# An attention and mixture-of-experts layer on one core: filler matmuls at the start, a third of the expert tiles turned by DMA, weight maxima in halves, and one load moved ahead

## The chip, the cores and the metric

The kernel runs on one core of a Trainium2 chip. The core has a matrix engine (TensorE, PE in the profile), VectorE (DVE), ScalarE (ACT), GpSimd (POOL) and SyncE (SP, which here only issues DMAs); data lie in HBM, in the on-chip memory of 128 partitions (SBUF), and matmul results in eight accumulation banks (PSUM). The metric is the device time of one execution in microseconds (us), as the median of several executions. Lower is better.

## The reference, cut to what matters

```python
x = hidden_states                      # (4, 512, 512) f32: 2048 tokens of width 512
xn = (x - mean) / sqrt(var + 1e-5)     # over the last axis
# attention: 32 query heads, 8 key/value heads, head size 128, causal
q, k, v = xn @ w_q, xn @ w_k, xn @ w_v
scores = einsum('bqhgd,bkhd->bhgqk', q, k) * 128 ** -0.5
attn = softmax(where(causal, scores, -inf)) @ v
# experts: 8 of them, the best 2 per token
logits = xn @ W_gate + b_gate
_, top_idx = top_k(logits, 2)
y_all = relu(einsum('bsd,edh->bseh', xn, W_e) + b_e)
y = take_along_axis(y_all, top_idx)    # 2 of the 8
out = x + attn @ w_o + y.mean(axis=2)
```

## The kernel before, in words

Every f32 matrix product is made of three f16 products. An operand is split into a high f16 half and a low f16 half that holds what is left; `products` (L1298) multiplies high by high, high by low and low by high into one bank. So a product with four blocks of the contracted axis is 12 matmuls of 512 columns.

The five engines run five instruction streams that are written out by hand, one block each, and meet at semaphores. Nothing is reordered by a planner: the order on an engine is the order of the code, and an instruction that waits holds up all that stands behind it on its engine. SP's stream issues nearly all DMAs, so a transfer can also be late because SP is still issuing another, or is waiting.

There are four stages.

1. Start. x is loaded, normalised and split (`xs`), turned by TensorE with an identity matrix (`turn_x`, L1340) and copied into `xt`. Weights get a power-of-two scale: VectorE takes the largest absolute value of each weight matrix per partition, and TensorE takes it across partitions with two small operations, `spread_turn` (L1306) and `spread_all` (L1312), between which VectorE works.
2. Keys, values and gate. 64 fills (`fill_kv`, L1318) of 12 matmuls; fill 0 is the first projection, fill 1 comes behind the small `spread_turn(FOR_K0)`.
3. Experts. The (token, expert) pairs are sorted into 39 tiles of 128 rows, each of one expert. POOL gathers the rows of tile i from the tensor `xrows` (L575); TensorE turns them with eight 128x128 transposes into a PSUM bank (`slot_rows`, L1383), ACT copies that to `xgT` (`copy_xg`, L725), TensorE makes the tile's product (`expert_product`, L1437), VectorE scales it and adds the bias (`expert_out`, L1130), ACT applies relu (`relu`, L768), and SP stores it to `yrows` (L446). Gathered rows, turned rows and results have three buffers each. On TensorE the order is product(i), slot_rows(i + 2), product(i + 1), and so on. In this stage the weights of the first attention group are loaded and scaled too.
4. Attention. 32 iterations (key/value head, batch) of four query tiles: 128 steps m. The loops of the engines run over n, and in one pass of n TensorE does the scores of step n + 2 (`fill_scores`), a query projection (`fill_q`), the value product of step n - 1 (`fill_o`), and the output product of step n - 3 (`fill_out`). VectorE masks the scores of n + 2 with their row maxima (`mask_rows`), ACT takes the exponentials, both split the probabilities of n + 1 and n + 2, and SP turns those of step n + 1 by DMA (`transpose_p`, L452), one transfer per step. Tile i of a step has i + 1 blocks of keys; the last iteration takes the tiles in the order 2, 3, 1, 0. `fill_o` needs the turned probabilities, and in the first step of an iteration also the stacked values that SP's `load_stack` (L427, five DMAs) brings.

Eight groups (one per key/value head, 16 steps each) have query and output weights of their own. They are loaded into one staging buffer of 128x2048 f32 in four DMAs (two in each of two steps), then `group_max` (L1142) takes the maximum of all 2048 columns on VectorE at the end of steps 3 and 11 of the 16, for the next group.

## Time and profile before

| | |
|---|---|
| median of 3 runs (lowest, highest) | 1373.35 us (1373.14, 1375.26) |
| the profiled execution | 1373.35 us |
| its span in the profile | 1371.5 us |
| TensorE busy | 1339.4 us, 98% |
| VectorE busy | 1028.5 us, 75% |
| ScalarE busy | 861.3 us, 63% |
| GpSimd busy | 342.0 us, 25% |

An engine's busy time is the time in which it had an instruction of its own under way; waits and DMA issues aren't in it. The profiled execution took 1373.35 us, of which the span of the profile is 1371.5 us: 1.85 us lie around it. Times below are counted from the start of the span. By the stretches of the trace TensorE was idle for 14.5 us in the first 24 us, for 2.4 us between 200 and 216.6 us (the first expert tiles), for 8.5 us between 320 and 1340 us (attention), and for 5.5 us from 1340 to 1371 us.

### The profile page before, as it was taken

To read this page: it belongs to the slowest core of one execution; us is meant where nothing else is said; L and a number is where in the kernel's file an instruction comes from. 1 tells how busy PE (TensorE), PEld (TensorE's weight loads), DVE (VectorE), ACT (ScalarE), POOL (GpSimd) and SP (SyncE) were. 2 spreads that over 40 slices of the span, in tenths; PEclk is the share of its full clock that TensorE was granted. 3 is DMA by queue.
4 is the path that set the end of the run, shared out by engine and by line. 5 is a ranking of instruction groups with operands and counts; after the bars stand their busy time and mean duration, and the time that the engine had idled before them with its cause. 6 is when DMAs were issued, how large, how long until landed. Compare 5 with 4: busy or idle time off the path is not lost.

```text
span 1371.5 us, 23474 instructions
## 1 busy us (share of the span) xinstructions
PE 1339.4 (98%) x7847; PEld 689.1 (50%) x7847; DVE 1028.5 (75%) x3038; ACT 861.3 (63%) x2063; POOL 342.0 (25%) x307
## 2 busy tenths in 40 slices
PE   5999999999999999999999999999999999999998
PEld 2554444554454555555555555455555555555544
DVE  7678743333889878888789897879778787877774
ACT  5562535554776767676766667676767676767663
POOL 2155612331042503151314232232303030303000
PEclk9999999999999999999999999999999999999999
DMA  6895256652667666676767675747565656655657
GB/s 225 274 291 185 95 157 211 203 175 67 139 130 146 138 119 138 126 160 119 149 106 157 125 162 100 153 100 160 107 146 114 116 115 124 129 114 105 115 110 206
DMA packets 428118, 199.22 MB, mean 145 GB/s; under 512 B 369184, under 2 KB 385568, under 8 KB 427872
## 3 DMA queue, kind: packets, MB, share of 16 engines
q1 hardware_dynamic: 422320, 179.11, 56.8%
q0 software_dynamic: 5680, 18.62, 5.1%
q8 instruction: 65, 1.06, 0.3%
q14 instruction: 53, 0.43, 0.1%
HBM read 78.40 MB, written 35.39 MB: 83 GB/s over the span
## 4 chain that ended last, share of the span: by engine, by line
PE 85%; DVE 11%; DMA 1%; ACT 1%; issue 1%; SPq 1%; DVEq 0%
PE gen L1302 29%; PE sco L1302 22%; PE outb L1302 14%; PE att L1515 12%; PE sco L1331 4%; DVE low_half L1247 3%; DVE high_half L1207 2%; PE gen L1331 1%; DVE cmax L1144 1%; DVE acc L1238 1%; PE att L1391 1%; DVE low_half L1225 1%; ACT high_half L807 1%; DVE low_half L1220 1%; DMA yrows<-high_half 1%
## 5 line engine op out<-in xcount | busy, mean ns | idle before, releaser
L807 ACT ACTIVATE high_half<-high_half,negmax,score_scale 128x160 f32<-128x160 f32 (+15 forms) x512 | 307.3, 601 | 193.1 <-DVE negmax L1213 193.0
L1207 DVE CUSTOM_DVE_ANT_0 high_half<-sco,causal 128x160 f32<-128x160 f32 (+15 forms) x512 | 197.7, 437 | 163.0 <-PE sco L1302 162.4
L835 ACT ACTIVATE low_half<-high_half,rinv 128x160 f16<-128x160 f32 (+15 forms) x512 | 224.7, 510 | 97.5 <-DVE rinv L1267 96.5
L1247 DVE SCALAR_TENSOR_TENSOR low_half<-high_half,rinv,low_half 128x32 f16<-128x32 f32 (+12 forms) x608 | 275.5, 516 | 0.0
L1302 PE MATMUL gen<-xt,high_half 128*128 128x512 f16 x1116 | 255.9, 379 | 0.0
L534 POOL TENSOR_SCALAR high_half<-high_half,cscale 128x512 f32<-128x512 f32 x64 | 100.3, 1567 | 554.5 <-ACT high_half L779 282.0
L1302 PE MATMUL gen<-high_half,low_half 128*128 128x512 f16 x1020 | 233.9, 379 | 0.0
L1515 PE MATMUL att<-low_half,high_half 128*128 128x512 f16 (+2 forms) x1344 | 210.2, 304 | 2.7 <-DMA high_half<-vrows 2.7
L1302 PE MATMUL sco<-high_half,low_half 128*128 128x32 f16 (+15 forms) x1536 | 201.8, 279 | 7.3 <-DVE rowmax L1207 7.2
L1515 PEld LDWEIGHTS att<-low_half,high_half 128*128 128x128 f16 x1344 | 126.5, 98 | 106.0 <-issue 4.4
L1302 PEld LDWEIGHTS gen<-xt,high_half 128*128 128x128 f16 x1116 | 108.1, 98 | 118.8
L1302 PEld LDWEIGHTS sco<-high_half,low_half 128*128 128x128 f16 x1536 | 120.9, 97 | 81.8 <-DVE rowmax L1207 15.8
L1302 PEld LDWEIGHTS gen<-high_half,low_half 128*128 128x128 f16 x1020 | 96.3, 98 | 100.6
L1302 PE MATMUL outb<-high_half,low_half 128*128 128x512 f16 x516 | 118.4, 379 | 1.2 <-DVE low_half L1220 1.2
L1302 PE MATMUL outb<-xt,high_half 128*128 128x512 f16 x516 | 118.4, 379 | 0.0
L1302 PE MATMUL sco<-low_half,high_half 128*128 x468 | 107.2, 379 | 0.7 <-issue 0.7
L821 ACT ACTIVATE low_half<-att 128x512 f16<-128x512 f32 x128 | 75.4, 589 | 37.7 <-PE att L1515 36.3
L807 ACT ACTIVATION_READ_ACCUMULATOR high_half<-high_half,negmax,score_scale 128x1 f32 x512 | 95.5, 187 | 0.0
L1225 DVE TENSOR_TENSOR low_half<-att,low_half 128x512 f16<-128x512 f32 x128 | 87.0, 680 | 5.5 <-ACT low_half L821 5.5
L1137 DVE SCALAR_TENSOR_TENSOR high_half<-sco,cundo,high_half 128x512 f32<-128x512 f32 x39 | 29.3, 751 | 76.5 <-PE sco L1302 72.3
L1302 PEld LDWEIGHTS outb<-xt,high_half 128*128 128x128 f16 x516 | 50.1, 98 | 55.0
L537 POOL TENSOR_TENSOR high_half<-high_half 128x512 f16<-128x512 f32 x64 | 75.1, 1174 | 5.3
(155 smaller groups left out, 1415.8 us busy)
## 6 DMA issues: line engine op xcount, KB each, us to landing
yrows<-high_half SPq DMA_DIRECT2D x39, 256.0 KB, 2.8
vrows<-high_half SPq DMA_DIRECT2D x32, 256.0 KB, 3.3
krows<-high_half SPq DMA_DIRECT2D x32, 256.0 KB, 2.2
high_half<-in_L_attn_w_q_dram SPq DMA_DIRECT2D x32, 256.0 KB, 3.4
high_half<-krows SPq DMA_DIRECT2D x32, 256.0 KB, 3.1
high_half<-vrows SPq DMA_DIRECT2D x32, 256.0 KB, 3.4
high_half<-in_L_attn_w_o_dram SPq DMA_DIRECT2D x32, 256.0 KB, 3.5
low_half<-in_L_ffn_W_e_dram SPq DMA_DIRECT2D x6, 1024.0 KB, 8.0
```

The lines of the kernel that those rows point to most:

```text
L534: pool.tensor_scalar(src, src, cscale[:, col:col + 1], None, ALU.mult).then_inc(pool_chain, 1)
L537: pool.tensor_tensor(low, src, high, ALU.subtract).then_inc(ready, 1)
L807: last = act.activation(row, row, ACT.Exp, bias=negmax[:, i, c:c + 1], scale=score_scale[:, (it // B) % 2:(it // B) % 2 + 1], accum_out=ro ...
L821: act.activation(oT[:, m % QT, HI].rearrange("p r (c q) -> p c r q", c=CT), att[m % 2][:, :].rearrange("p (c r q) -> p c r q", c=CT, r=R), ...
L835: last = act.activation(ps_split[i][:, HI, c, 0:w], pr[i][:, at:at + w], ACT.Copy, scale=rinv[:, i, c:c + 1])
L1137: dve.scalar_tensor_tensor(out=y[:, i % RING, :], in0=ybank[i % RING][:, :], scalar=cundo[:, bass.ds(e + WE[0], 1)], in1=be[:, bass.ds(e, ...
L1207: ins = dve.tensor_tensor_reduce(pr[i][:, a:a + w], sco[score_bank(f)][:, at:at + w], causal[:, S - w:S], 1.0, LOWEST, ALU.add, ALU.max, r ...
L1225: dve.tensor_tensor(oT[:, m % QT, LO].rearrange("p r (c q) -> p c r q", c=CT), att[m % 2][:, :].rearrange("p (c r q) -> p c r q", c=CT, r= ...
L1247: return dve.scalar_tensor_tensor(out=dst, in0=pr[i][:, at + src:at + src + n], scalar=rinv[:, i, c:c + 1], in1=p[:, HI, c, src:src + n], ...
L1302: ins = pe.matmul(dst, stat(a), mov(b), start=(i == 0 and m == 0), stop=(i == n - 1 and m == len(PARTS) - 1))
L1331: ins = pe.matmul(bank[:, :], xt[:, x, k, t0:t0 + P], wv[half][:, k, y, :], start=(k == 0 and m == 0), stop=(k == KT - 1 and m == len(PART ...
L1515: ins = pe.matmul(bank[:, c0 * P:c1 * P], v, p, start=(n == 0), stop=(n >= len(passes) - 4), skip_group_check=True)
```

## The change

It has five pieces.

- TensorE runs 20 filler matmuls of 512 columns (`keep_busy`) ahead of its first work, and 3, 2, 2 and 4 more between the pieces of work that follow, up to the first projection. They write a bank that is filled later anyway.
- Expert tiles 5, 8, 11, ... 38 (12 of the 39) are turned by a DMA transpose that SP issues, from the gathered rows straight into `xgT`. Their eight TensorE transposes and their ACT copy fall away. Gathered and turned rows have four buffers instead of three; the third and fourth are for the tiles with i % 3 == 2, by turns.
- The stores of the expert results move from SP to ACT, behind each relu, and ACT waits for its own relu before it issues one. The load of the first output weights is issued in the turn of tile 17 on SP rather than behind the store of tile 15.
- `group_max` works in two halves of 1024 columns. In attention the first half stands at the end of the step before, the second half and a joining maximum stand where the whole one stood. Each half has a semaphore of its own.
- The stacked values of the last iteration are loaded before the DMA transpose of step 124, where they were loaded behind it.

```diff
@@ buffers and slots
-        xgT = hi_part(16384, 3072).rearrange("p (r s k c) -> p r s k c", r=RING, s=2, k=KT)
-        xg = hi_part(20480, 3072).rearrange("p (r n) -> p r n", r=RING)
+        xgT = hi_part(16384, 4096).rearrange("p (r s k c) -> p r s k c", r=4, s=2, k=KT)
+        xg = hi_part(20480, 4096).rearrange("p (r n) -> p r n", r=4)
+        def by_dma(i):
+            return i % 3 == 2 and i > 2
+        def tile_slot(i):
+            return 2 + i // 3 % 2 if i % 3 == 2 else i % 3
+        def use_of_slot(i):
+            return i // 6 if i % 3 == 2 else i // 3
+        def turned_before(i):
+            return i - i // 3 + (i > 2)
+        def dma_turned_before(i):
+            return use_of_slot(i) - (tile_slot(i) == 2)
@@ SP, experts
-            for i in range(NS):
-                sp.wait_ge(relu_done, i + 1)
-                sp.dma_start(yrows[i * P:(i + 1) * P, :], y[:, i % RING, :]).then_inc(y_stored[i % RING], 16)
-                if i == 15:
+            for i in range(5, NS, 3):
+                slot = tile_slot(i)
+                sp.wait_ge(xg_loaded[slot], 16 * (use_of_slot(i) + 1))
+                if use_of_slot(i):
+                    sp.wait_ge(y_filled, i - 5)
+                sp.dma_start(xgT[:, slot].rearrange("p s k c -> p (s k) c"), xg[:, slot],
+                             transpose=True).then_inc(xgT_turned[slot - 2], 16)
+                if i == 17:
@@ SP, attention
+                if n // QT + 1 == NIT - 1 and n % QT == 3:
+                    sp.wait_ge(o_filled, n - 3)
+                    load_stack(NIT - 1)
                 if is_step(n + 1):
                     transpose_p(n + 1)
-                if n % QT == 3 and n > 3 and n // QT + 1 < NIT:
+                if n % QT == 3 and n > 3 and n // QT + 1 < NIT - 1:
@@ POOL, the gather of tile i
-                if i >= RING:
-                    pool.wait_ge(xg_filled, i - RING + 1)
+                if use_of_slot(i) and by_dma(i) and dma_turned_before(i):
+                    pool.wait_ge(xgT_turned[tile_slot(i) - 2], 16 * dma_turned_before(i))
+                elif i == 8:
+                    pool.wait_ge(xg_filled, 3)
+                elif use_of_slot(i):
+                    pool.wait_ge(xg_filled, turned_before(i - 2))
@@ ACT, experts
             def relu(i):
                 act.wait_ge(y_out, i + 1)
                 act.activation(y[:, i % RING, :], y[:, i % RING, :], ACT.Relu, scale=0.5).then_inc(relu_done, 1)
+                act.wait_ge(relu_done, i + 1)
+                act.dma_start(yrows[i * P:(i + 1) * P, :], y[:, i % RING, :]).then_inc(y_stored[i % RING], 16)
...
-                if i + 2 < NS:
+                if i + 2 < NS and not by_dma(i + 2):
                     copy_xg(i + 2)
@@ DVE, weight maxima
-            def group_max(g, col, turn):
-                dve.wait_ge(group_loaded, 16 * R * (2 * g + turn + 1))
-                link(dve.tensor_reduce(cmax[:, col:col + 1], stage_w, AX_X, ALU.max, apply_absolute_value=True))
+            def group_max(g, col, turn, half):
+                dve.wait_ge(group_loaded[half], 16 * (R // 2) * (2 * g + turn + 1))
+                ins = dve.tensor_reduce(half_max[:, half:half + 1], stage_w[:, half * 1024:(half + 1) * 1024], AX_X,
+                                        ALU.max, apply_absolute_value=True)
+                if half:
+                    link(ins)
+                    link(dve.tensor_tensor(cmax[:, col:col + 1], half_max[:, 0:1], half_max[:, 1:2], ALU.max))
...
+                if at == Q_MAX - 1:
+                    group_max(g, WQ[g], 0, 0)
+                if at == O_MAX - 1:
+                    group_max(g, WO[g], 1, 0)
                 if at == Q_MAX:
-                    group_max(g, WQ[g], 0)
+                    group_max(g, WQ[g], 0, 1)
@@ TensorE, start
+            def keep_busy(n):
+                for _ in range(n):
+                    pe.matmul(kvb[KVB - 1][:, :], ident[:, :], ident[:, :].unsqueeze(1).broadcast_to([P, 4, P]),
+                              start=True, stop=True)
+            keep_busy(20)
             turn_x(0)
+            keep_busy(3)
             spread_turn(FOR_V0, few)
+            keep_busy(2)
             turn_x(1)
+            keep_busy(2)
             spread_all(FOR_V0, few)
             turn_x(2)
+            keep_busy(4)
             for f in range(FILLS_KV):
@@ TensorE, experts
-                pe.wait_ge(xgT_done, i + 1)
+                if by_dma(i):
+                    pe.wait_ge(xgT_turned[tile_slot(i) - 2], 16 * (dma_turned_before(i) + 1))
+                else:
+                    pe.wait_ge(xgT_done, turned_before(i + 1))
...
-                if i + 2 < NS:
+                if i + 2 < NS and not by_dma(i + 2):
                     slot_rows(i + 2)
```

What the change moves, at three places. First SP's queue in the expert stage, before (L412 and L416 are the weights of the first group, L420 and L424 its keys and values, L446 the result stores):

```order
L412 DMA high_half<-in_L_attn_w_q_dram 128x512 x4
L420 DMA high_half<-krows 128x1024
L424 DMA high_half<-vrows 128x1024
L420 DMA high_half<-krows 128x1024
L424 DMA high_half<-vrows 128x1024
L446 DMA yrows<-high_half 128x512 x16
L416 DMA high_half<-in_L_attn_w_o_dram 128x512 x4
L446 DMA yrows<-high_half 128x512 x23
```

And now (L431 and L435 the weights, L439 and L443 keys and values, L468 the DMA transposes of the expert tiles):

```order
L431 DMA high_half<-in_L_attn_w_q_dram 128x512 x4
L439 DMA high_half<-krows 128x1024
L443 DMA high_half<-vrows 128x1024
L439 DMA high_half<-krows 128x1024
L443 DMA high_half<-vrows 128x1024
L468 DMA_TRANSPOSE high_half<-high_half 128x8x128 x5
L435 DMA high_half<-in_L_attn_w_o_dram 128x512 x4
L468 DMA_TRANSPOSE high_half<-high_half 128x8x128 x7
```

39 stores have left SP's queue, and 12 DMA transposes stand in it, the first right behind the loads for attention.

Second VectorE between the end of step 2 and the masking of step 5 in the first group, before (L1247 splits probabilities, L1267 is the inverse of the row sums, L1207 the masking):

```order
L1247 SCALAR_TENSOR_TENSOR low_half<-high_half,rinv,low_half 128x480
L1247 SCALAR_TENSOR_TENSOR low_half<-high_half,rinv,low_half 128x512
L1267 RECIPROCAL rinv<-rowsum 128x4
L1207 ISA high_half,rowmax<-sco,causal 128x160
L1207 ISA rowmax 128x1
L1207 ISA high_half,rowmax<-sco,causal 128x256
```

And now (L1285, L1305 and L1245 are the same three, L1176 is half of a maximum):

```order
L1285 SCALAR_TENSOR_TENSOR low_half<-high_half,rinv,low_half 128x480
L1285 SCALAR_TENSOR_TENSOR low_half<-high_half,rinv,low_half 128x512
L1305 RECIPROCAL rinv<-rowsum 128x4
L1176 TENSOR_REDUCE half_max<-high_half 128x1
L1245 ISA high_half,rowmax<-sco,causal 128x160
L1245 ISA rowmax 128x1
L1245 ISA high_half,rowmax<-sco,causal 128x256
```

Half of the maximum now stands ahead of the masking; the other half stands 19 rows further down, with the join, where the whole one was.

Third SP's queue for the last iteration, before (L459 turns probabilities, and its third size is the number of 128-column blocks; L432 loads the stacked values, L491 stores results):

```order
L459 DMA_TRANSPOSE low_half<-low_half 128x32x128
L459 DMA_TRANSPOSE low_half<-low_half 128x24x128
L432 DMA high_half<-vrows 32x4x128 x3
L432 DMA high_half<-vrows 64x4x128 x2
L459 DMA_TRANSPOSE low_half<-low_half 128x32x128
L459 DMA_TRANSPOSE low_half<-low_half 128x16x128
L459 DMA_TRANSPOSE low_half<-low_half 128x8x128
L491 DMA out_dram<-acc 128x4x512 x3
```

And now (L482 and L451 are the same two, L517 the stores):

```order
L482 DMA_TRANSPOSE low_half<-low_half 128x32x128
L451 DMA high_half<-vrows 32x4x128 x3
L451 DMA high_half<-vrows 64x4x128 x2
L482 DMA_TRANSPOSE low_half<-low_half 128x24x128
L482 DMA_TRANSPOSE low_half<-low_half 128x32x128
L482 DMA_TRANSPOSE low_half<-low_half 128x16x128
L482 DMA_TRANSPOSE low_half<-low_half 128x8x128
L517 DMA out_dram<-acc 128x4x512 x3
```

The five loads have moved ahead of the transpose of 24 blocks that opens the last iteration.

## Rows read from the trace of the kernel before

**Rows 1.** waits of TensorE: us in total, times, longest us.

```profile
PE sco L1302 <- DVE rowmax L1207: 7.2, 9, 1.2
```

**Rows 2.** timeline: start us, us, engine, line, [idle before <-its end].

```profile
17.25 4.46 PE L1331 MATMUL sco<-high_half,xt 128*128 128x512 f16 x12 [1.13 <-DVE high_half L942]
...
22.78 0.22 PE L1310 MATMUL gen<-identb,abf 128*2 128x128 bf16 x1 [0.62 <-DVE abf L873]
```

**Rows 3.** one stretch: length, PE busy, granted clock, DMA share, GB/s.

```profile
11.00:17.20 6.20, 3.35 (x26) 1.00 0.89 309
```

**Rows 4.** timeline of one expert tile.

```profile
219.71 2.75 PE L1302 MATMUL sco<-low_half,high_half 128*128 x12
219.91 1.02 ACT L731 ACTIVATE high_half<-att 128x1024 f16<-128x1024 f16 x1 [2.05 <-PE att L1391]
...
222.29 0.61 PE L1391 MATMUL att<-ident,high_half 128*128 128x128 f16 x8
...
222.74 2.75 PE L1302 MATMUL sco<-low_half,high_half 128*128 x12
```

**Rows 5.** timeline of the first expert tiles.

```profile
202.78 0.62 ACT L770 ACTIVATE high_half<-high_half 128x512 f32<-128x512 f32 x1
...
214.55 0.75 DVE L1137 SCALAR_TENSOR_TENSOR high_half<-sco,cundo,high_half 128x512 f32<-128x512 f32 x1 [2.53 <-DMA yrows<-high_half]
...
216.66 2.76 PE L1302 MATMUL sco<-low_half,high_half 128*128 x12 [0.65 <-issue]
```

**Rows 6.** line L446, first store: ns to issue, min/median/max; us to landing.

```profile
L446 SPq DMA_DIRECT2D yrows<-high_half x1: 437/437/437, 206.1 to 206.1; - x1
...
DMA to landing us min/median/max: 8.2/8.2/8.2
```

**Rows 7.** another stretch, as in rows 3, without an engine.

```profile
210.00:212.00 2.00, 1.00 1.01 385
```

**Rows 8.** line L459: ns to issue, min/median/max; us to landing.

```profile
L459 SPq DMA_TRANSPOSE low_half<-low_half x128: 1232/2850/5582, 339.2 to 1353.0; - x128
...
DMA to landing us min/median/max: 3.1/5.5/9.4
```

**Rows 9.** the page's DMA issues: count, KB each, median us to landing.

```profile
yrows<-high_half SPq DMA_DIRECT2D x39, 256.0 KB, 2.8
...
high_half<-xrows,high_half POOLq DMA_INDIRECT x39, 3.6
```

**Rows 10.** timeline around weight maxima.

```profile
9.11 1.22 DVE L928 TENSOR_REDUCE cmax<-high_half 128x1 f32<-128x1024 f32 x1 [0.86 <-DMA high_half<-in_L_attn_w_v_dram]
...
420.60 0.29 DVE L1207 CUSTOM_DVE_ANT_0 high_half<-sco,causal 128x160 f32<-128x160 f32 x1
...
426.64 2.25 DVE L1144 TENSOR_REDUCE cmax<-high_half 128x1 f32<-128x2048 f32 x1
...
429.94 0.66 PE L1302 MATMUL sco<-high_half,low_half 128*128 128x384 f16 x3 [0.92 <-DVE rowmax L1207]
...
550.78 0.32 DVE L1207 CUSTOM_DVE_ANT_0 high_half<-sco,causal 128x160 f32<-128x160 f32 x1 [1.18 <-PE sco L1302]
...
560.23 0.66 PE L1302 MATMUL sco<-high_half,low_half 128*128 128x384 f16 x3 [0.87 <-DVE rowmax L1207]
```

**Rows 11.** timeline of the last iteration.

```profile
1329.80 4.81 SPq L459 DMA_TRANSPOSE low_half<-low_half  x1
...
1335.89 3.58 SPq L459 DMA_TRANSPOSE low_half<-low_half  x1
...
1339.29 2.67 DVE L1247 SCALAR_TENSOR_TENSOR low_half<-high_half,rinv,low_half 128x384 f16<-128x384 f32 x5
...
1345.00 3.60 PE L1515 MATMUL att<-low_half,high_half 128*128 128x512 f16 x12 [2.69 <-DMA high_half<-vrows]
...
1351.06 2.60 PE L1515 MATMUL att<-low_half,high_half 128*128 128x512 f16 x15
```

**Rows 12.** line L459, the transpose of 32 blocks at 1342.8 us.

```profile
DMA to landing us min/median/max: 7.1/7.1/7.1
```

34 lines of the change are left out of this document (19 added, 15 removed).

## The prediction

> **What bounds the kernel now.** I read the busy shares first: TensorE has work of its own for 1339.4 of 1371.5 us. So a gain is either work taken off TensorE or one of its 32 us of idle time, and each edit has to be followed to one of these. The second view is the waits of TensorE: the reader is to see that the largest wait inside attention is on VectorE's masking, 7.2 us in 9 pieces, none above 1.2 us [rows 1]. The third is the timeline around each place that the change touches. The profiled execution took 1373.35 us (span 1371.5 and 1.85 around it), which is also the median of the runs, so the sum is made against 1373.35.
>
> **Fillers at the start.** The 12 matmuls of the first projection take 4.46 us from 17.25 on, up to 0.43 us for 512 columns, which is the 1.2 GHz level, where a warm product takes 2.59 us [rows 2, 4]. (The granted clock reads 1.00 there all the same [rows 3]; I go by the durations.) If the fillers raise the clock before that, the projection ends earlier, but not by the whole difference, as it waits for four weight pieces. What counts is what comes next. Fill 1 stands behind a small operation that starts at 22.78 and waits for VectorE's rounded maximum [rows 2]. VectorE gets there through a maximum of 2048 columns and four small operations, and nothing in that chain is late because of TensorE. So TensorE finishes earlier and then waits longer for the same event: 0 gained, at most the 0.2 us by which the small operations would be quicker. The price has another side. 11 fillers stand between 11.0 and 17.2 us, where TensorE was idle for 6.20 - 3.35 = 2.85 us [rows 3]. At 0.22 us each they are 2.4 us and fit; if the clock is still low they are 11 x 0.43 = 4.7 us, and up to 1.9 us go on the path through the scales, which all of the following 64 fills inherit. I take 0, bounds -0.2 and +1.9.
>
> **Tiles turned by DMA.** In the steady expert stage a tile takes 222.74 - 219.71 = 3.03 us: 2.58 for the product and 0.45 for the eight transposes [rows 4]. TensorE is never idle there, so a tile without transposes saves the whole 0.45 us if its data are in time. 11 of the 12 tiles (8 to 38) lie in the steady stretch: 11 x 0.45 = 5.0 us.
>
> Are they in time? POOL may gather tile i as soon as tile i - 1 has been gathered, whose buffer comes free after product(i - 6). From there to product(i) lie five products and three turns, 5 x 2.58 + 3 x 0.45 = 14.3 us. The chain needs 0.95 us for the gather ahead, 3.6 for its own landing [rows 9], and a DMA transpose of 8 blocks. The same size exists in attention: the shortest of the 128, 1.23 us to issue and 3.1 to land, and the longest of any size landed after 9.4 [rows 8]. That is 7.7 us, at worst 14.0. The cover holds, by 6.6 and by 0.3 us. If it were gone, each tile could lose what it saves and more, the first rival below.
>
> ACT loses 12 copies of 1.02 us and gains 39 waits for its own relu and 39 DMA issues. Three tiles need 2 x 1.02 + 3 x 0.62 = 3.9 us of copies and relus [rows 4, 5], and now last 3 x 2.58 + 2 x 0.45 = 8.64, so 1.58 us per store are free. No store is issued from ACT in this trace. The first one took SP 0.44 us [rows 6], the shortest DMA transpose 1.23 [rows 8]; both leave room. I take 0.6 with the wait, hidden. The results have three buffers, so a store has some 8.6 - 1.5 = 7 us to land, against 2.8 [rows 9].
>
> **Tile 5 and the first store.** Ahead of its product at 216.66 TensorE was idle for 2.4 us [rows 5]. The trace gives the cause: VectorE's output of tile 3 at 214.55 waited 2.53 us for the first result store, which SP could issue only at 206.1, behind eight loads, and which landed 8.2 us later [rows 5, 6]; the rounding that TensorE's next small operation waits for stands behind that output. Now ACT issues this store right after relu(0), at 202.78 + 0.62 + 0.2. Even with the same 8.2 us it lands at 211.8, and the output of tile 3 can start before 212.7, which is when it must to keep TensorE going. That wait falls. What is late next: the DMA transpose of tile 5 takes the store's old place in SP's queue, at 206.1. Its product would be due at 213.6 (216.66 less the stall and one turn, and a little for what stands between). In that place the store landed at 214.4; a transpose is a little slower; and the 16 DMA engines are full (share 1.01 between 210 and 212 us) [rows 7], so the stores that now go in between on ACT's queue hold it up. I take 215.6 for the landing and 215.8 for the product: 0.9 us gained of 216.66. Bounds: 213.6 (3.1 us gained), and for the other side 8.2 + 9.4 - 3.1 = 14.5 us from 206.1, that is 220.6 (4 us lost).
> The Trainium skill, "DMA: Bandwidth & Descriptors", section "Issuing engines are not separate DMA queues", says that DMAs started by different engines run on the same 16 DMA engines and interleave, and that starting them elsewhere saves only sequencer time. By this rule the move to ACT buys no transfer time here, and the transpose of tile 5 pays for the stores ahead of it; had ACT a path of its own, the transpose would land at about 214.7 and the gain be 1.8 instead of 0.9. The full DMA share agrees with the rule; which of the two holds no run here shows yet.
>
> **Maxima in halves.** Before, 2.25 us at the end of step 3; a maximum over 1024 columns takes 1.22 [rows 10]. So VectorE does 1.22 us a step earlier, and 1.22 + 0.19 (the join, by the pitch of such small operations) in the old place: there 0.85 less, together 0.35 more. The 14 places in attention are of three kinds. In seven VectorE waits for TensorE's scores before and behind the maximum, and no stall follows: 0. In two (the maxima at 556.9 and 883.3) VectorE is idle for 1.18 us before it masks the scores of the step before (550.78) [rows 10]. The first half fits there, and the stall of 0.87 us (and 1.22) that follows shrinks by 0.8: -1.7. In five (360.9, 426.6, 622.5, 753.0, 949.4) the masking starts with no idle time at all (420.60) [rows 10], as additions on POOL have held VectorE up. There nothing absorbs the first half, and the stall (0.92 at 429.94) grows by 0.35: +1.7. The sum is 0. Bounds: all seven stalls gone, -6.8 (the 7.2 of the wait row without two small ones); all seven grown, +2.5.
>
> **The last stacked values.** The last iteration opens with a wait of 2.69 us for them, after which 12 matmuls take 3.60 us, at 1.2 GHz, where they take 1.8 at 2.4 [rows 11]. SP issues a transpose from 1335.89 to 1339.47, then the five loads until 1342.7, and the last lands at 1344.8. Now the loads go first. The transpose of step 123 is issued by 1334.6 [rows 11], so the loads take 1334.7 to 1337.9 and push the transpose of step 124 from 1335.89 to 1337.9. With the median landing of 5.5 us [rows 8] it is there at 1343.4, and TensorE, free at 1342.3, waits 1.1 us instead of 2.7. Its product ends at 1345.2 (still warm), the next at 1347.8. Then comes the product of step 125. Its probabilities are split by 1341.9 [rows 11], the transpose of 32 blocks lands 7.1 us later [rows 12], at 1349.0, where it was issued at 1342.8 before. So the wait moves: TensorE idles again for 1.2 us, and that product starts at 1349.0 instead of 1351.2. From there on TensorE is the chain, to the end: -2.2. Bounds: the clock drops in that second wait and 15 matmuls cost some 1.8 more, -0.4; both transposes land as fast as their issue allows (3.58 and 4.81 us), -4.3.
>
> **Sum.** 0 - 5.0 - 0.9 + 0 - 2.2 = -8.1; 1373.35 - 8.1 = 1365.2 us.
>
> **Rivals.**
> - *The DMA-turned tiles come late (slower).* Place: product(i) of tiles 8 to 38. The cover is 14.3 us, of which 4.6 go before the transpose starts; so it decides from a landing of 9.7 us on. For it: the largest landing in the trace is 9.4, and the transfers go beside gathers and stores. Against it: that is for up to four times the blocks, and the DMA share in the steady tiles leaves room. To end slower than before by more than the measurement can tell (0.2%, 2.7 us), the 11 tiles must lose 10.8 us against the forecast, 1.0 each, a landing of 10.7 us; at 12 us, 2.3 each and 25 in all: 1390.
> - *ScalarE becomes the bound through the stores.* From 1.58 us per store on. At 2.0 us 13 groups of three tiles are each 1.3 us longer than forecast, 1382. Against it: 0.44 us for the same store on SP [rows 6].
> - *The maxima pay.* If POOL's additions shift against VectorE's work, the first half finds room everywhere and the seven stalls go: -6.8 in place of 0, 1358.4. For it: POOL's pace is tied to VectorE's, so it can shift. Against it: tied as it is, it starts from the same VectorE instruction as before.
> - *The clock is low in both places.* 1.9 us more at the start and 1.8 more at the end: 1368.9.
> - *The change doesn't do what it says*: tile 5 late by the whole bound, the rest as forecast, 1370.0.
>
> **How the numbers follow.** Forecast with small deviations 70%, low clock in one or both places 8%, maxima pay 8%, tile 5 late 6%, late DMA tiles 4%, ScalarE 4%. The range from 1360.5 to 1370 holds the forecast, the low clock and most of the tile 5 case, and part of the maxima case; 8 in 10. Below the forecast it takes 3.1 - 0.9 from tile 5, 2.1 from the end and some from the maxima; above it 1.9 and 1.8 from the clock and 1 from the maxima. Faster by over 0.2% is all but the two slow rivals and a little of tile 5: 0.90; same 0.04; slower 0.06.
>
> **What would show it.** Right: tiles 6 to 38 with three in 8.6 us and no TensorE wait between them; fill 1 still starting at about 22.9 with the first projection over well before; a wait of TensorE for the DMA transpose of tile 5 up to about 215.8; stalls behind the maxima shorter in two places and longer in five; at the end two waits of about 1.1 us, each for turned probabilities, and none for stacked values. Wrong: fill 1 late by over 0.5 us, TensorE waits at every third expert tile, ACT without idle time there, or a last iteration whose matmuls run at 0.43 us.

## The result

The changed kernel takes 1376.46 us (median of 22 runs, 1373.56 to 1379.71) where the kernel before takes 1373.18 us in the same job (1370.77 to 1377.84): ratio 1.0021, 95% interval 1.0013 to 1.0029. It is slower by a little more than 0.2%, where 8.1 us of gain were forecast, and it lies 6.5 us above the upper end of the range. The profiled execution took 1374.46 us (span 1372.6).

The page of the changed kernel, the busy times first, then a row of the DMA issues (count, KB each, median us to landing):

```profile
PE 1341.6 (98%) x7782; PEld 685.5 (50%) x7782; DVE 1033.8 (75%) x3070; ACT 850.9 (62%) x2051; POOL 341.4 (25%) x307
...
yrows<-high_half ACTq DMA_DIRECT2D x39, 256.0 KB, 3.8
```

TensorE is busier than before (1341.6 against 1339.4 us), although 96 transposes of it fell away: the fillers are in this number. The waits of TensorE tell more (us in total, times, longest us):

```profile
PE sco L1344 <- DMA high_half<-high_half: 8.1, 1, 8.1
PE sco L1344 <- DVE rowmax L1245: 5.7, 7, 1.4
...
PE att L1571 <- DMA low_half<-low_half: 1.9, 1, 1.9
```

The first row wasn't there before. It is one wait, for the DMA that turns expert tile 5. The second answers to [rows 1] and went from 7.2 to 5.7 us (a further 1.0 us at the first maximum now stands under no releaser); the third took the place of the wait for stacked values in [rows 11]. The timeline around tile 5 (start us, us, engine, line, idle time before it and what ended it):

```profile
214.02 0.62 PE L1433 MATMUL outb<-ident,high_half 128*128 128x128 f16 x8 [1.02 <-DMA high_half<-xrows,high_half]
214.57 0.22 PE L1352 MATMUL gen<-identb,abf 128*1 128x128 bf16 x1
222.84 4.88 PE L1344 MATMUL sco<-low_half,high_half 128*128 x12 [8.06 <-DMA high_half<-high_half]
227.55 0.61 PE L1433 MATMUL att<-ident,high_half 128*128 128x128 f16 x8
228.00 5.34 PE L1344 MATMUL sco<-low_half,high_half 128*128 x24
```

The small operation behind the scale runs at 214.57 and no longer at 215.79, so the old stall is gone as forecast. But the product of tile 5 starts at 222.84, where it started at 216.66 [rows 5], and takes 4.88 instead of 2.76 us: most of its 12 matmuls run at 0.43 us, the 1.2 GHz level. So product 6 starts at 228.00 instead of 219.71 [rows 4]: 8.29 us lost. The DMA itself (line L468: ns to issue, min/median/max, start; then us to landing), and DMA load in the same time (stretch, its length, granted clock, DMA share, GB/s are the last three columns):

```profile
L468 SPq DMA_TRANSPOSE high_half<-high_half x1: 2864/2864/2864, 206.0 to 206.0; - x1
...
DMA to landing us min/median/max: 16.6/16.6/16.6
```

```profile
210.00:212.00 2.00, 2.00 (x11) 0.91 (x10) 1.07 (x3) 0.00 (x0) 0.28 (x1) 1.00 1.09 371
212.00:214.00 2.00, 0.99 (x5) 0.26 (x3) 0.76 (x4) 0.63 (x1) 0.00 (x0) 1.00 1.32 98
214.00:216.00 2.00, 0.77 (x9) 0.53 (x9) 0.48 (x1) 1.02 (x1) 0.94 (x1) 1.00 1.23 74
216.00:218.00 2.00, 0.00 (x0) 0.00 (x0) 0.27 (x1) 0.63 (x1) 0.00 (x0) 0.73 1.03 131
218.00:220.00 2.00, 0.00 (x0) 0.00 (x0) 0.00 (x0) 0.00 (x0) 0.00 (x0) 0.50 0.96 146
220.00:222.00 2.00, 0.00 (x0) 0.00 (x0) 0.00 (x0) 0.00 (x0) 0.00 (x0) 0.50 0.87 231
```

Up to 212 the engines move 371 GB/s at a full share, as before [rows 7]. Then the share stays at 0.9 to 1.3 and the bytes fall, to 74 GB/s at the lowest, a fifth. Stores and gathers under way then are about as late as the transpose: the store issued at 209.42 lands after 15.7 us, the gathers of 208.1 and 209.3 after some 16. While TensorE waits, its granted clock falls to 0.50, the 1.2 GHz level.

From there the kernel gains. The distance to the kernel before is +8.29 us at product 6, +4.07 at the first product behind the experts (323.39 against 319.32), +3.59 at the output product at 1323.96 (1320.37), and +1.17 at the last output product (1366.66 against 1365.49). So the steady expert tiles gave 4.2 us, attention 0.5 and the last iteration 2.4. The two profiled executions differ by 1.11 us, which this explains. The medians differ by 3.3 us, and what makes up the other 2 isn't shown: in a second profile (e16 below) the wait is 10.08 us, but the product behind it is shorter, and product 6 starts only 0.5 us later than here.

### The profile page after: what moved, and what is told of

Same layout as the page of the kernel before. It is cut to its first block, busy times and chain, and to the rows that moved or that the text cites. A ratio compares the mean times of both kernels' runs of the same rounds, so it can differ in the third digit from the quotient of the medians.

```text
span 1372.6 us, 23362 instructions
## 1 busy us (share of the span) xinstructions
PE 1341.6 (98%) x7782; PEld 685.5 (50%) x7782; DVE 1033.8 (75%) x3070; ACT 850.9 (62%) x2051; POOL 341.4 (25%) x307
## 4 chain that ended last, share of the span: by engine, by line
PE 85%; DVE 10%; DMA 2%; ACT 1%; SPq 1%; issue 1%; DVEq 0%
PE gen L1344 29%; PE sco L1344 22%; PE outb L1344 14%; PE att L1571 12%; PE sco L1373 4%; DVE low_half L1285 3%; DVE high_half L1245 2%; PE gen L1373 1%; DMA high_half<-high_half 1%; DVE half_max L1176 1%; DVE acc L1276 1%; DVE low_half L1263 1%; DVE low_half L1258 1%; DMA high_half<-in_L_attn_w_v_dram 1%; ACT high_half L839 1%
## 5 line engine op out<-in xcount | busy, mean ns | idle before, releaser
L1245 DVE CUSTOM_DVE_ANT_0 high_half<-sco,causal 128x160 f32<-128x160 f32 (+15 forms) x512 | 197.8, 437 | 157.3 <-PE sco L1344 156.5
L1285 DVE SCALAR_TENSOR_TENSOR low_half<-high_half,rinv,low_half 128x32 f16<-128x32 f32 (+12 forms) x608 | 275.0, 515 | 0.0
```

What stands on the lines that cost most here:

```text
L1245: ins = dve.tensor_tensor_reduce(pr[i][:, a:a + w], sco[score_bank(f)][:, at:at + w], causal[:, S - w:S], 1.0, LOWEST, ALU.add, ALU.max, r ...
L1285: return dve.scalar_tensor_tensor(out=dst, in0=pr[i][:, at + src:at + src + n], scalar=rinv[:, i, c:c + 1], in1=p[:, HI, c, src:src + n], ...
```

## The experiments

All ratios are to the kernel before in the same job. Its median was 1372.79, 1373.21, 1373.22 and 1373.23 us in the four jobs.

### Is it the place of the transpose in SP's queue?

Theory A: the transpose of tile 5 is late as it stands behind eight loads. Theory B: a DMA transpose runs slowly, and slows the rest, while large transfers of other queues are beside it. Four kernels move only this transpose.

**e1_tile5_tensor**: TensorE turns tile 5 again.

```diff
-            return i % 3 == 2 and i > 2
+            return i % 3 == 2 and i > 5
...
-            for i in range(5, NS, 3):
+            for i in range(8, NS, 3):
```

> The changed kernel with one edit: tile 5 too is turned by TensorE, so 11 DMA transposes are left (tiles 8 to 38), none of them behind the loads for attention. Both theories on the wait at tile 5 (A: the transpose is late because it stands behind eight loads in SP's queue; B: a DMA transpose runs slowly, and holds up the rest, while large transfers of other queues are under way beside it) expect the same of this run: the wait of 8.1 us and the slow product behind it (4.9 us instead of 2.6) go, one turn of 0.45 us comes back, so 10 us less than the changed kernel, about 1366.5 us and 0.5% under the kernel before. If the loss sat elsewhere (fillers, halves, stores from ACT), this run would stay at 1374 or above.

1366.82 us, ratio 0.9954 (0.9942 to 0.9967), no wait at tile 5, and 402 GB/s between 212 and 214. All that the change lost, and more, goes with this one transfer.

**e2_turn_before_loads** and **e3_turn_between_loads**: the transpose is issued before the eight loads, or behind the four weight loads and before those of keys and values. **e4_turn_after_loads**: it is issued when all eight have landed.

```diff
+            def turn_tile_5():
+                sp.wait_ge(xg_loaded[3], 16)
+                sp.dma_start(xgT[:, 3].rearrange("p s k c -> p (s k) c"), xg[:, 3],
+                             transpose=True).then_inc(xgT_turned[1], 16)
+
             for r in range(R):
                 load_group_q(0, r)
+            turn_tile_5()                  # e3; in e2 ahead of the loop above
             for it in range(2):
                 load_k(it)
                 load_v(it)
+            for it in range(2):            # e4 only, and then turn_tile_5() here
+                sp.wait_ge(k_loaded[it], 16)
+                sp.wait_ge(v_loaded[it], 16)
-            for i in range(5, NS, 3):
+            for i in range(8, NS, 3):
```

> The changed kernel with the DMA transpose of tile 5 issued ahead of all eight loads for attention, at about 202 us. A: it lands 3 to 5 us after its issue, no wait at tile 5, about 1366 us. B: the same, as only one gather and one store are beside it then; if it lands after more than 8 us even here, B holds in its strong form. The eight loads come 1.3 us later, the first weight maximum with them, which costs up to 1 us at tile 5's small operation.

1368.36 us, ratio 0.9970 (0.9959 to 0.9981). It landed 3.6 us after its issue. But now the weight loads, the maximum over them and its rounding are later:

```profile
215.91 0.22 PE L1358 MATMUL gen<-identb,abf 128*1 128x128 bf16 x1 [1.85 <-DVE abf L911]
216.78 4.45 PE L1350 MATMUL sco<-low_half,high_half 128*128 x12 [0.65 <-issue]
```

The idle 2.5 us in two pieces cost another 1.7 us through the clock (4.45 against 2.76). That is more than the 1 us that was expected for this.

> The changed kernel with the DMA transpose of tile 5 issued behind the four weight loads and ahead of the four loads of keys and values, at about 204 us. A: half the queue is ahead of it, landing some 8 us after issue or sooner, by 212 us, no wait, about 1366 us. B: stores 0 and 1, gather 6 and the four loads behind it run beside it; it lands more than 10 us after issue, after 214 us, and a wait of 1 us or more is left, 1368 to 1375 us.

1364.85 us, ratio 0.9938 (0.9922 to 0.9955). The product of tile 5:

```profile
214.86 2.76 PE L1350 MATMUL sco<-low_half,high_half 128*128 x12 [0.25 <-issue]
```

No wait for a DMA, 1.8 us earlier than in the kernel before, warm. This kernel beats both.

> The changed kernel in which SP waits until the four loads of keys and values have landed, and only then issues the DMA transpose of tile 5, at about 212 us, with an empty queue of its own. A: it lands 3 to 6 us later, at 215 to 218, the wait at tile 5 is 2 to 4 us instead of 8, about 1369 us. B: stores and gathers of other queues are under way beside it, it takes 8 us or more and lands after 220, the wait stays 6 us or more and the time at 1374 or above.

1372.14 us, ratio 1.0000 (0.9986 to 1.0014). Issued at 214.52, it landed after 5.3 us, although three stores and three gathers were under way at some time in these 5.3 us:

```profile
220.04 5.00 PE L1353 MATMUL sco<-low_half,high_half 128*128 x12 [5.23 <-DMA high_half<-high_half]
```

The landing is what A expects; the wait and the time lie between the two theories, as the loads were all down only at 214.4 and not at 212. A doesn't explain why behind loads that land at about 212 the transpose needs until 222.6.

### What makes it late there?

**e5_plain_copy_there**: same place, same bytes, no transposing.

```diff
-                sp.dma_start(xgT[:, slot].rearrange("p s k c -> p (s k) c"), xg[:, slot],
-                             transpose=True).then_inc(xgT_turned[slot - 2], 16)
+                if i == 5:
+                    sp.dma_start(xgT[:, slot].rearrange("p s k c -> p (s k c)"), xg[:, slot]
+                                 ).then_inc(xgT_turned[slot - 2], 16)
```

> The changed kernel, but the DMA of tile 5, at the same place of SP's queue behind the eight loads, copies its 256 KB without transposing (tile 5 of the experts is then computed from untransposed values; nothing else changes). Theory A (only the place in the queue is late: the loads ahead land until about 212, and what is left is slow because stores and gathers share the engines): a plain copy is as late as the transpose, TensorE waits 6 to 8 us for it and the time is that of the changed kernel, about 1374 to 1377. Theory B (it is the transpose itself that moves little while it holds the DMA engines, the windows 212 to 216 with 98 and 74 GB/s at a share of 1.2 to 1.3): the copy lands by about 214 to 215, no low windows, TensorE waits under 2 us, and the time is 1364 to 1368.

1368.06 us, ratio 0.9958 (0.9942 to 0.9975). Its issue and landing, TensorE behind it, and two stretches:

```profile
L469 SPq DMA_DIRECT2D high_half<-high_half x1: 572/572/572, 206.4 to 206.4; - x1
...
DMA to landing us min/median/max: 8.8/8.8/8.8
```

```profile
215.53 2.76 PE L1348 MATMUL sco<-low_half,high_half 128*128 x12 [1.57 <-DMA high_half<-high_half]
```

```profile
212.00:214.00 2.00, 1.95 (x16) 1.00 (x14) 1.21 (x5) 0.76 (x2) 0.00 (x0) 1.00 1.05 408
214.00:216.00 2.00, 0.47 (x3) 0.32 (x4) 0.67 (x1) 1.42 (x2) 0.94 (x1) 1.00 1.03 359
```

8.8 us instead of 16.6, product 5 at 215.53, and no slow stretch: the place alone costs little, the transposing in this place 7.8 us. A falls as it stood.

**e6_turn_by_act_queue**: ScalarE issues the transpose behind the store of tile 1.

```diff
-            for i in range(5, NS, 3):
+            sp.wait_ge(xgT_turned[1], 16)
+            for i in range(8, NS, 3):
...
                 relu(i)
+                if i == 1:
+                    act.wait_ge(xg_loaded[3], 16)
+                    act.dma_start(xgT[:, 3].rearrange("p s k c -> p (s k) c"), xg[:, 3],
+                                  transpose=True).then_inc(xgT_turned[1], 16)
```

> The changed kernel, with the transpose of tile 5 issued at the same time (about 206.4) by ScalarE behind the store of tile 1, so that it has none of the eight loads ahead of it in its queue, but the same transfers beside it. Theory A (place in the queue): it lands about 5 to 7 us after its issue, at 212 to 214, TensorE does not wait for it, 1365 to 1368. Theory B (transfers beside it slow it): it lands as late as behind the loads, TensorE waits 4 us or more, 1371 or above. What ScalarE spends on the issue (1.2 to 3 us) delays its next copy and relu in both.

1373.50 us, ratio 1.0000 (0.9990 to 1.0011). Without one load ahead of it in its own queue it still took 12.1 us, 3.14 of them for the issue. (That issue also holds up ScalarE's next copy, for which TensorE waits 0.86 us at 211.43.) A stretch of it, and TensorE's wait:

```profile
212.00:214.00 2.00, 2.00 (x11) 0.91 (x10) 0.98 (x4) 0.63 (x1) 0.00 (x0) 1.00 1.36 178
```

```profile
219.22 4.90 PE L1349 MATMUL sco<-low_half,high_half 128*128 x12 [4.37 <-DMA high_half<-high_half]
```

The place behind the loads in one queue isn't needed for it to be late, though it was 4.5 us later there. The Trainium skill, "DMA: Bandwidth & Descriptors", section "Issuing engines are not separate DMA queues", says that transfers started by different engines share the same 16 DMA engines; this run agrees, as ACT's queue bought only 4.5 of the 16.6 us.

**e7_no_stores_beside**: stores of tiles 1 to 4 cut to 16 of 512 columns; four DMAs in the stage before fill these rows with other values, and ScalarE waits for them once. **e13_alone_behind**: besides, POOL gathers tile 6 only when the transpose has landed.

```diff
+                if f == 40:
+                    for t in range(4):
+                        sp.dma_start(yrows[(t + 1) * P:(t + 2) * P, :], acc[:, t, :]).then_inc(rows_set, 16)
...
+                n = 16 if i in (1, 2, 3, 4) else D
+                if i == 1:
+                    act.wait_ge(rows_set, 64)
-                act.dma_start(yrows[i * P:(i + 1) * P, :], y[:, i % RING, :]).then_inc(y_stored[i % RING], 16)
+                act.dma_start(yrows[i * P:(i + 1) * P, :n], y[:, i % RING, :n]).then_inc(y_stored[i % RING], 16)
...
+                if i == 6:                       # e13 only
+                    pool.wait_ge(xgT_turned[1], 16)
```

> The changed kernel, with the stores of expert tiles 1 to 4 cut to 16 of 512 columns (the rest of these rows keeps other values, written about 60 us earlier, so that the output differs), so that from 206 to 218 almost no store is under way beside the transpose of tile 5; gathers and loads stay. If the stores beside it are what stretches the transpose from about 5 to 10.6 us after the last load has landed: TensorE waits 1 to 3 us instead of 8, time 1366 to 1370. If they are not: the wait stays 6 to 8 us, time 1373 to 1377.

1369.92 us, ratio 0.9969 (0.9950 to 0.9987), its runs from 1363.8 to 1373.7. It landed after 10.3 us; TensorE waited 3.01 us.

> The changed kernel with the stores of tiles 1 to 4 cut to 16 columns (as before, the output differs) and the gathers of tiles 6 and later held until the transpose of tile 5 has landed: it then stands behind the eight loads as in the changed kernel, with next to nothing beside it. If gathers and stores beside it are what stretches it: it lands at 216 or earlier, 9 to 10 us after its issue (6 us of loads ahead and its own 3 to 4). If its place behind the loads is enough: 12 us or more. The whole time says nothing here, as the held gathers delay tile 6.

1370.50 us in one run. Issue and landing, and two stretches:

```profile
L472 SPq DMA_TRANSPOSE high_half<-high_half x1: 2042/2042/2042, 206.3 to 206.3; - x1
...
DMA to landing us min/median/max: 8.0/8.0/8.0
```

```profile
212.00:214.00 2.00, 1.30 (x7) 0.39 (x4) 1.20 (x5) 0.63 (x1) 0.00 (x0) 1.00 1.23 22
214.00:216.00 2.00, 0.00 (x0) 0.00 (x0) 0.61 (x1) 0.00 (x0) 1.17 (x2) 1.00 0.05 4
```

Behind the same eight loads, with next to nothing beside it, it lands after 8.0 us, at 214.3. So of the 16.6 us some 2.3 come from gathers (10.3 - 8.0) and some 6.3 from stores (16.6 - 10.3); each is one execution, and the split may not be additive. The row of 212 to 214 fits the lateness of the neighbours: the share of the 16 engines is 1.23 while the profile counts 22 GB/s, and even the cut stores of 8 KB each land after 7.0 and 4.8 us, those issued at 206.7 and 209.7.

The Trainium skill, "Advanced Engine Details and Errata", section "X-Bar Transpose (TRN2)", says that transposing DMAs on trn2 are as fast as regular ones. With next to nothing beside it the trace agrees as far as it goes (8.0 against the 8.8 us of the plain copy, which had neighbours; a plain copy without them wasn't run); beside stores and gathers it doesn't (16.6 and 17.5 against 8.8), and there the measurement decides.

**e16_after_again**: the changed kernel once more.

> The changed kernel once more, for a second profile of tile 5 on another chip or day. If the late landing is the rule, not an accident of one execution: TensorE again waits over 5 us for the transpose of tile 5, product at 1.2 GHz, DMA windows between 212 and 218 under 150 GB/s, time 1374 to 1379, ratio 1.001 to 1.003. If it was an accident: a landing under 12 us and 1366 to 1370.

1376.26 us, ratio 1.0022 (1.0006 to 1.0038). It landed after 17.5 us:

```profile
223.79 4.41 PE L1344 MATMUL sco<-low_half,high_half 128*128 x12 [10.08 <-DMA high_half<-high_half]
```

So the late landing is no accident of one execution. The stretch from 212 to 214 has 185 GB/s, above the 150 that was expected, the two behind it 114 and 78. The product behind the longer wait is shorter than in the first profile, 4.41 against 4.88 us. The place of e3 is as steady on the other side: six more profiles of kernels built on it (e8, e9, e11, e12, e14, e15) have landings of 5.8 to 6.0 us and product 5 between 213.5 and 215.5.

The landings together, in us from the issue:

| transfer of tile 5 | loads ahead of it and not waited for | stores, gathers beside it | landing |
|---|---|---|---|
| transpose (e2) | none | few | 3.6 |
| transpose (e4) | none | both | 5.3 |
| transpose (e3's place, six profiles) | four | both | 5.8 to 6.0 |
| transpose (e13) | eight | neither | 8.0 |
| plain copy (e5) | eight | both | 8.8 |
| transpose (e7) | eight | gathers | 10.3 |
| transpose by ACT (e6) | eight, in SP's queue | both | 12.1 |
| transpose (the changed kernel, e16) | eight | both | 16.6, 17.5 |

Of the eight one has often landed before the transfer is issued (in the changed kernel at 204.9 us), so that seven or eight are unfinished.

Neither A nor B holds alone. In these profiles it takes all three: a transpose, close to two megabytes of loads unfinished ahead of it, and stores and gathers that pile up with it behind them.

### The last stacked values

**e10_before_last_stack**: the kernel before with this part alone.

```diff
+                if n // QT + 1 == NIT - 1 and n % QT == 3:
+                    sp.wait_ge(o_filled, n - 3)
+                    load_stack(NIT - 1)
                 if is_step(n + 1):
                     transpose_p(n + 1)
```

> The kernel before with one change alone: the last stacked values are loaded ahead of the last transposes. The prediction's term: 2.2 us faster (0.4 to 4.3), ratio about 0.9984. Rival (the loads only push the last transposes back, so that the wait moves): no faster, ratio 1.0 or above.

1373.28 us, ratio 1.0005 (0.9992 to 1.0017): no gain. Its last iteration:

```profile
1337.47 2.61 PE L1518 MATMUL att<-low_half,high_half 128*128 128x512 f16 x15 [1.60 <-DMA low_half<-low_half]
...
1343.05 1.96 PE L1518 MATMUL att<-low_half,high_half 128*128 128x512 f16 x12
...
1350.45 2.61 PE L1518 MATMUL att<-low_half,high_half 128*128 128x512 f16 x15 [2.84 <-DMA low_half<-low_half]
```

The wait for stacked values [rows 11] is gone, the product behind it is warm, and two waits for turned probabilities, 4.4 us, stand in its place.

**e14_e11_stack_behind** takes the part out of the fastest version, **e15_e11_again** is its measure.

> The fastest version so far (transpose of tile 5 between the loads, halves at two places) with the last stacked values loaded where the kernel before loads them. By the prediction's term it is 2.2 us slower than e15_e11_again; by what the part alone gave (ratio 1.0005) it is the same within 1 us, with one wait of about 2.7 us for the stacked values in place of waits of 2 to 3 us for turned probabilities.

> The fastest version once more, as the measure for the one above: ratio 0.992 to 0.995 as before (1364.25 us then).

1365.10 us (0.9942, 0.9928 to 0.9956) and 1364.64 us (0.9934, 0.9921 to 0.9948): 0.5 us apart by the medians, 1.0 by the means of five runs each, where the sum has 2.2. The wait of e14 is the old one:

```profile
1337.54 3.56 PE L1586 MATMUL att<-low_half,high_half 128*128 128x512 f16 x12 [2.41 <-DMA high_half<-vrows]
```

From the output product ahead of the last iteration to the last one it is 45.12 us in the kernel before and 44.75 in e14. In the 16 profiles that have the part it is 42.70 (the changed kernel) to 45.57 (e12), 43.84 on average. So it is worth about 1.1 us there, and changes by more than that from one execution to the next.

### The maxima in halves

**e9_e3_whole_maxima**: e3 with whole maxima in attention. **e11_e3_two_halves**: halves only where the trace of the changed kernel had lost its stall. **e12_e3_again** is the measure.

```diff
+                halved = ((2, 1), (5, 0))        # e11; () in e9
+                if at == Q_MAX - 1 and (g, 0) in halved:
-                if at == Q_MAX - 1:
                     group_max(g, WQ[g], 0, 0)
```

> The kernel with the transpose of tile 5 between the loads, with all 14 maxima of the attention taken whole again (the two of the expert stage stay in halves). By the waits of the two traces (6.77 us of stalls before, 6.33 after) the halves are worth about 0.4 us: the time is 0.4 us above that of e12_e3_again, at most 1 us. Rival (the halves pay as meant, each stall shortened by half): 3 us above it.

> The kernel with the transpose of tile 5 between the loads, with the attention's maxima in halves only at the two places whose stall vanished (O of group 2, Q of group 5; 0.87 and 1.22 us before, none after) and whole at the other twelve. If the stalls of each place are its own: 2.1 us of stalls go, and 1.65 us of added ones at the other places too, so 1.6 us faster than e12_e3_again. If the halves only trade places with other work of VectorE: no difference.

> The kernel with the transpose of tile 5 between the loads once more, as the measure for the two above on the same chip. Both theories of tile 5 expect what it gave: a ratio of 0.992 to 0.995 and no wait of TensorE for the transpose.

e9 1366.68 us (0.9947, 0.9933 to 0.9962), e11 1364.25 (0.9935, 0.9920 to 0.9950), e12 1366.82 (0.9952, 0.9936 to 0.9968). All 14 halves are worth nothing measurable (with them it is 0.14 us slower, where 0.4 faster was expected); the two well-placed ones alone 2.6 us by the medians, and no run of e11 was as slow as the fastest of e12 or e9. But e12 is the kernel of e3, which in its own job had 0.9938, as good as e11's 0.9935. So the size of this gain isn't settled. One of the two places, in e9 and then what stands there in e11:

```profile
555.36 0.66 PE L1362 MATMUL sco<-high_half,low_half 128*128 128x384 f16 x3 [0.87 <-DVE rowmax L1256]
```

```profile
551.79 2.05 PE L1362 MATMUL sco<-high_half,low_half 128*128 128x288 f16 x12
553.68 2.75 PE L1362 MATMUL gen<-xt,high_half 128*128 128x512 f16 x12
```

The stall of 0.87 us is gone and the 12 matmuls run through. The stalls behind maxima sum to 6.72 us in e9, 6.36 in e12 and 5.09 in e11. That explains 1.3 of the 2.6 us; the last iteration, which ran cold in the profile of e12, differs by another 2.5 there, and no run shows that the halves have to do with it.

### The fillers

**e8_e3_no_fillers**: e3 without the 31 fillers.

```diff
-            keep_busy(20)
...
-            keep_busy(4)
```

> The kernel with the transpose of tile 5 between the loads (1364.85), without the 31 filler matmuls ahead of the first projection. My prediction priced them at 0 (between -0.2 and +1.9 us worth): the time stays 1364.6 to 1365.2. The rival (the fillers gain because the first projection then runs at 2.4 GHz instead of waiting on it): without them 1.5 us or more slower, 1366.4 or above.

1365.66 us, ratio 0.9939 (0.9917 to 0.9960), against 0.9938 and 0.9952 with them. That interval is nearly 3 us to either side and can't tell 0 from 1.5; the traces can. Its start, and that of the changed kernel:

```profile
17.19 5.22 PE L1379 MATMUL sco<-high_half,xt 128*128 128x512 f16 x12 [1.12 <-DVE high_half L980]
...
22.79 0.22 PE L1358 MATMUL gen<-identb,abf 128*2 128x128 bf16 x1
22.94 1.25 PE L1379 MATMUL sco<-high_half,xt 128*128 128x512 f16 x5
```

```profile
18.35 2.15 PE L1373 MATMUL sco<-high_half,xt 128*128 128x512 f16 x9 [0.37 <-DVE high_half L974]
...
22.70 0.22 PE L1352 MATMUL gen<-identb,abf 128*2 128x128 bf16 x1 [1.76 <-DVE abf L905]
22.85 1.47 PE L1373 MATMUL sco<-high_half,xt 128*128 128x512 f16 x6
```

The first projection is over at about 20.5 instead of 22.4 us, and TensorE then waits 1.76 us more for VectorE. 0.09 us are left.

## Why the prediction was wrong, by its steps

- **Fillers, 0.** Right. Fill 1 starts at 22.85 where it started at 22.93, and without the fillers it starts at 22.94 (e8). None of the 11 fillers on the way cost anything either: the turns ran at 0.62 us, warm.
- **Eleven steady tiles, -5.0.** Right in mechanism, 0.8 too large: -4.2. The landings are 3.1 to 5.9 us, far below the 9.7 at which the first rival decides, and in this profile no tile waits for one. The cover was thinner than that, though: in four later profiles (e1, e9, e12, e15) one tile at 258 to 260 us waits 0.4 to 1.0 us for its transpose. In e12 this is tile 20, whose gather runs beside the loads of the output weights and lands after 6.9 us, where the sum took the median of 3.6, and its transpose after 6.6. The largest piece missing is a stop of 0.62 us at 272.27, which the profile puts down to no release, right behind the small operation of the scales. The stores on ScalarE were cheaper than the 0.6 us taken: 0.33 us an issue.
- **Tile 5 and the first store, -0.9.** This is the step that failed. Its first half held: the first store no longer delays tile 3, and the small operation runs 1.2 us earlier. Its second half put the landing of the transpose at 215.6, "a little slower" than the store that stood there, with 14.5 us from its issue as the outer bound. It took 16.6 (and 17.5 in e16). The bound was made from transposes of attention. There SP's own queue carries 119 of the 129 MB between 330 and 1340 us, so that few of them met a large transfer of another queue. Here a store, two gathers and more stores were beside it, and e5, e7 and e13, one profile each, show that the kind of transfer and these neighbours together make the difference: 8.8 us for a plain copy, 8.0 for a transpose alone, 16.6 for a transpose among them. The step said that the stores in between hold the transpose up; it took about a microsecond for this where it is more than six. And it priced only the wait. The wait also lowered the granted clock to 0.50, which made the product 2.1 us longer (4.88 against 2.76). Together product 6 was late by 8.3 us where 0.9 of gain stood in the sum: 9.2 of the 9.3 us by which the profiled execution missed the forecast; the other steps' errors cancel. The median missed it by 11.3 us, and the last 2 of these no profile shows.
- **Maxima, 0.** Right as a sum (all of attention up to the last iteration gave -0.5) and in its pattern: the stalls went at O of group 2 and Q of group 5, and grew at places where the prediction has VectorE held up by additions on POOL (0.92 to 1.38 us at 434.71, 0.81 to 1.17 at 630.10). e11, with halves at the first two places only, is the fastest kernel, but how much of it is their doing is open (above).
- **Last stacked values, -2.2.** The trace of the changed kernel has -2.4, which looks right and isn't quite: it shows one wait of 1.91 us, not two of 1.1 and 1.2, and another execution of the same code can give next to nothing. By e10 the part alone gave nothing (1.0005), by the 16 profiles about -1.1. The step took the median landing of 5.5 us for the first transpose and, for the one of 32 blocks, the 7.1 it had taken with nothing of this ahead; with the loads moved ahead TensorE waited for one or the other in each of the 16 profiles, 1.9 to 4.4 us in all.

The changed kernel's last iteration, to be set beside [rows 11]:

```profile
1345.18 0.62 PE L1344 MATMUL sco<-high_half,low_half 128*128 128x32 f16 x12
1347.72 1.96 PE L1571 MATMUL att<-low_half,high_half 128*128 128x512 f16 x12 [1.91 <-DMA low_half<-low_half]
1349.52 2.75 PE L1344 MATMUL gen<-high_half,low_half 128*128 128x512 f16 x12
1352.21 2.61 PE L1571 MATMUL att<-low_half,high_half 128*128 128x512 f16 x15
```

Of the rivals the last one, tile 5 late by its whole bound, was nearest (1370.0, 6%). It failed by the same two things: a bound from rows without the neighbours, and no price for the clock behind a long wait. With tile 5's transpose two lines earlier in SP's stream the same change gives 1364.85 us, near the forecast of 1365.2; in the repeat it gave 1366.82. The fastest version is e11, that place and halves at two maxima: 1364.25 and 1364.64 us, 8.6 to 9.0 us faster than the kernel before.

**Still open.** Why a transpose among other transfers moves so few bytes is only described here (shares of 0.9 to 1.9 at 22 to 208 GB/s between 212 and 216), not explained. By queue, the trace of the changed kernel has 370 packets with 0.11 MB between 212 and 214 in SP's queue, and POOL's 13 packets take 45% of the 16 engines' time, which is 1.1 us each; with the plain copy of e5, POOL's 75 packets take 33%, 0.14 us each. Nor is it settled why neighbours cost so much only where loads are unfinished too: e4 had stores and gathers beside it and landed in 5.3 us. The number of loads ahead also isn't separated from the moment at which stores and gathers join, as every place in SP's queue changes both. The split by neighbours (6.3 for stores, 2.3 for gathers) rests on one execution each, and e7's runs scatter over 10 us.

## What to carry to other kernels

Before a transfer is put somewhere in a queue, list what is under way in all the other queues at that time, and bound its landing by rows of the same kind with the same neighbours; where there are none, the bound is wider than the longest row. A DMA transpose goes right behind bulk loads only where nothing else piles up: with stores and gathers beside it, it took 5.3 us when all loads were down and 6 behind four of them, but behind eight 16 and more, and held the others up as well. When one tile of a pattern meets another stage's traffic, take it out of the pattern or give it a place of its own; here that is worth some 10 us (1366.82 and 1364.85 against 1376.46).

## What the runs showed of the hardware that was not expected

- A DMA transpose of 256 KB behind eight loads takes 8.0 us alone, 10.3 with gathers beside it, 16.6 and 17.5 with stores too; a plain copy among the same stores and gathers takes 8.8.
- In the stretches of 2 us between 212 and 216 that lie within its flight the DMA share is 0.9 to 1.9 and the profile counts 22 to 208 GB/s. In e5 the same stretches have 408 and 359, in e1 402 and 289, the last at a share of 0.76.
- The issue of such a transpose keeps its engine for 1.23 us in the quiet stretch, 1.6 between the loads, 2.0 to 3.1 behind them and 3.14 on ScalarE. A plain copy in that place takes 0.57 on SP, a store 0.33 on ScalarE.
- A wait of 8.06 us cost TensorE a further 2.1 us on the product behind it, at a granted clock of 0.50; one of 10.08 us 1.7 (e16: 4.41 against 2.76), one of 3.0 us still 1.4 (e7: 4.13).
